# Clearing four accumulator planes and loading a table ahead of an edge loop, and feeding its products from PSUM

## The edit

Four of the six planes are cleared, and an exponential is taken once, before ScalarE enters the loop; the other two planes stay at the ends of steps 3 and 4. From the third group on, VectorE copies the 12 numbers for each partition that a group's unit vectors take into a spare corner of PSUM at the head of a step, once `turn_sums` of TensorE's step k-1 has come, and the products read them there. `norms` moves ahead of the products.

```diff
--- before.py
+++ after.py
@@ -317,10 +317,10 @@
                 s.ring = ring
                 s.gathered = [sem(f"{tag}gathered{i}") for i in range(ring)]
                 (s.idx, s.prod, s.dot, s.zt_ps, s.zt_sb, s.f_ps, s.o0, s.hid, s.hid_ps, s.hid_t, s.scores, s.neg_top,
-                 s.exp, s.hot, s.norm, s.coef, s.eo, s.sel, s.scattered, s.added, s.turn_heads, s.turn_sums) = (
+                 s.exp, s.hot, s.norm, s.coef, s.eo, s.sel, s.scattered, s.added, s.turn_heads, s.turn_sums, s.units) = (
                     sem(tag + n) for n in ("idx", "prod", "dot", "zt_ps", "zt_sb", "f_ps", "o0", "hid", "hid_ps", "hid_t",
                                            "scores", "neg_top", "exp", "hot", "norm", "coef", "eo", "sel", "scattered",
-                                           "added", "turn_heads", "turn_sums"))
+                                           "added", "turn_heads", "turn_sums", "units"))
 
         main, wide = GroupSems("", RING), GroupSems("wide_", 1)
         loc_ready, agg_final = sem("loc_ready"), sem("agg_final")
@@ -411,6 +411,10 @@
         def coef_ps(s):
 
             return ps3[:, s, 384:384 + TG * 5].rearrange("p (t k) -> p t k", k=5)
+
+        def unit_ps(s):
+
+            return ps3[:, s, 444:444 + TG * 3].rearrange("p (t m) -> p t m", m=3)
 
         def iota_ps(s):
 
@@ -1140,14 +1144,25 @@
             def copy_hid_of(s):
                 return act.activation(hid_t[:, s, :, :].rearrange("p c e -> p (c e)"), ps1[:, 1, 0:TG // 2 * 128], ACT.Copy)
 
+            def clear_plane(q):
+
+                act.activation(agg[:, q, :], zero[:, 0:1].to_broadcast([128, NW]), ACT.Copy).then_inc(agg_zeroed, 1)
+
             def clear(i, k):
 
-                if isinstance(i, int) and 0 <= k < 6:
-                    if k == 4:
-                        act.wait_ge(kv_ready, 1)
-                    act.activation(agg[:, k, :], zero[:, 0:1].to_broadcast([128, NW]), ACT.Copy).then_inc(agg_zeroed, 1)
-
+                if isinstance(i, int) and k in LATE_PLANES:
+                    act.wait_ge(kv_ready, 1)
+                    clear_plane(LATE_PLANES[k])
+
+            LATE_PLANES = {3: 4, 4: 5}
             act.wait_ge(xn_written, 16 * 2 * NB)
+            clear_plane(0)
+            clear_plane(1)
+            act.activation(ln_fin[:, 3, 0:1], zero[0:P, 0:1], ACT.Exp)
+            for q, batches in ((2, 3), (3, NB)):
+                for k in (0, 1):
+                    act.wait_ge(head_ready[k], batches)
+                clear_plane(q)
             for k in (0, 1):
                 act.wait_ge(head_used[k], NB)
 
@@ -1158,7 +1173,7 @@
                 exps(i, k - 2)
                 if k + AHEAD >= RING and (k + AHEAD) % HALF == 0:
                     stage_idx(i, k + AHEAD)
-                clear(i, k + 1)
+                clear(i, k)
 
             steps(act, step, -1, FIRST, TURNS, G + 2)
 
@@ -1424,10 +1439,27 @@
                 dve.wait_ge(main.gathered[s], 16 * TG * (i + o // RING + 1))
                 if not isinstance(i, int) or o >= 1:
                     dve.wait_ge(main.dot, RING * i + o)
-                products_of(s, RING * i + o).then_inc(main.prod, 1)
-
-            def products_of(s, g):
-                r = edge_r[:, bass.ds(TG * g, TG), :].unsqueeze(2).to_broadcast([128, TG, M, 3])
+                if not isinstance(i, int) or o >= 2:
+                    dve.wait_ge(main.units, RING * i + o - 1)
+                    products_of(s, unit_ps((o + 1) % 2)).then_inc(main.prod, 1)
+                else:
+                    products_of(s, edge_r[:, TG * o:TG * o + TG, :]).then_inc(main.prod, 1)
+
+            def units(i, o):
+
+                if not group(i, o) or isinstance(i, int) and o < 2:
+                    return
+                g = RING * i + o
+                if isinstance(i, int) and o == 2:
+                    dve.wait_ge(rows_ready, 1)
+                if not isinstance(i, int) or o >= 7:
+                    dve.wait_ge(main.turn_sums, g)
+                if not isinstance(i, int) or o >= 4:
+                    dve.wait_ge(main.prod, g - 1)
+                dve.tensor_copy(unit_ps((o + 1) % 2), edge_r[:, bass.ds(TG * g, TG), :]).then_inc(main.units, 1)
+
+            def products_of(s, units_of):
+                r = units_of.unsqueeze(2).to_broadcast([128, TG, M, 3])
                 return dve.tensor_tensor(prod[:, :, :, :], xg[:, s, :, 128:320].rearrange("p t (u m) -> p t u m", m=3), r,
                                          ALU.mult)
 
@@ -1605,8 +1637,9 @@
                 dve.tensor_tensor(row, row, mixed[:, :], ALU.add).then_inc(mix_added, 1)
 
             def step(i, k):
+                units(i, k + 2)
+                norms(i, k - 3)
                 products(i, k + 2)
-                norms(i, k - 3)
                 dots(i, k + 2)
                 inverses(i, k - 3)
                 hots(i, k - 3)
@@ -1632,7 +1665,7 @@
                 dve.wait_ge(wide.added, 1)
                 with dve.Fori(0, G) as g:
                     dve.wait_ge(wide.gathered[0], 16 * TG * (g + 1))
-                    products_of(0, g).then_inc(wide.prod, 1)
+                    products_of(0, edge_r[:, bass.ds(TG * g, TG), :]).then_inc(wide.prod, 1)
                     dve.wait_ge(wide.prod, g + 1)
                     dve.tensor_reduce(xg[:, 0, :, 0:M], prod[:, :, :, :], AX.X, ALU.add).then_inc(wide.dot, 1)
                     r = edge_r[:, bass.ds(TG * g, TG), :]
```

## The program it belongs to

```python
r = edge_vector / (norm(edge_vector) + 1e-12)        # one unit vector (3 numbers) for each edge
sh1 = SQ3 * r
s0, s1 = _lin(x0[src], x1[src], ls0, ls1)            # gathered rows, 64 scalars and 64 vectors of 3
dot = jnp.einsum('eum,em->eu', x1, sh1) / SQ3        # inside _fctp: product with r, sum over the 3
h0, h1 = _lin(*_fctp(s0, s1, sh1, ...), lh0, lh1)
sc = jax.nn.leaky_relu(h0) @ lsc * INV_MUL
act = jax.nn.softmax(concatenate([sc, zeros]), axis=-1)
msgs = act * tp2_flat
agg = jax.ops.segment_sum(msgs, dst, num_segments=3125)
...
x = x + gnn + mix
x = x + ffn(layernorm(x))                            # top 2 of 8 experts
```

## The kernel as it stood

| | before |
|---|---|
| time, median of 3 runs (lowest to highest) | 1300.36 us (1297.69 to 1307.13) |
| profiled execution: its own time, its span | 1298.5 us, 1296.8 us |
| busy share of the span: TensorE, VectorE, ScalarE, GpSimd | 86%, 59%, 49%, 49% |
| chain that ended last, shares of the span | TensorE 74%, VectorE 8%, issue 8%, ScalarE 4% |
| 250 to 700 us, inside the loop: TensorE, VectorE, ScalarE, GpSimd busy | 396.81, 336.46, 202.27, 277.02 us |
| granted TensorE clock, 80 to 120 us and 250 to 700 us | 0.70, 0.91 |
| products (line 1431), all 104: mean, idle time of VectorE just before them | 952 ns, 1.8 us in all |

### Its profile

How to read it: one execution, slowest core, us unless ns; L and a number is a source line. 1 busy time by engine, 2 the same in 40 slices (tenths; PEclk the granted TensorE clock), 3 DMA queues, 4 the chain that set the end, 5 groups by cost and what they waited for, 6 DMA issues and landing times.

```text
span 1296.8 us, 27165 instructions
## 1 busy us (share of the span) xinstructions
PE 1108.8 (86%) x8001; PEld 1046.4 (81%) x8002; DVE 767.4 (59%) x1942; ACT 630.6 (49%) x1948; POOL 637.4 (49%) x700
## 2 busy tenths in 40 slices
PE   1467888889889888898888889769999999999993
PEld 1367788788878887898887879569999999999993
DVE  6877777777768777777777846663333333333330
ACT  4247444444435444444444448326555565656550
POOL 2573565666666656666666223023454444444441
PEclk9987998889898889898989989889999999999997
DMA  6431333232332323333223103528422222222224
GB/s 165 142 93 46 90 86 88 83 88 84 88 89 86 87 78 94 86 88 88 86 82 86 34 17 112 180 96 310 127 32 40 32 40 32 36 36 36 36 31 113
DMA packets 47378, 108.51 MB, mean 84 GB/s; under 512 B 13814, under 2 KB 24871, under 8 KB 45160
## 3 DMA queue, kind: packets, MB, share of 16 engines
q0 software_dynamic: 30720, 69.24, 21.8%
q1 hardware_dynamic: 16308, 37.47, 8.9%
q10 hardware_dynamic: 308, 1.28, 0.3%
HBM read 90.88 MB, written 20.27 MB: 86 GB/s over the span
## 4 chain that ended last, share of the span: by engine, by line
PE 74%; DVE 8%; issue 8%; ACT 4%; another core or an unknown queue 3%; DMA 1%; DVEq 1%; SPq 0%; POOL 0%; POOLq 0%; ACTq 0%
PE ps L813 20%; PE ps L961 15%; PE ps L975 15%; PE ps L741 7%; PE ps L790 4%; PE ps L726 3%; PE ps L773 2%; PE ps L864 1%; ACT e L1115 1%; PE ps L860 1%; PE ps L945 1%; PE ps L761 1%; PE ps L889 1%; PE ps L861 1%
## 5 line engine op out<-in xcount | busy, mean ns | idle before, releaser
L556 POOL DMA_INDIRECT xg<-xn_rows,idx_st x416 | 419.9, 1009 | 294.4 <-issue 108.1
L813 PE MATMUL ps<-sel,xg 128*128 128x120 f32 x2496 | 324.8, 285 | 34.1 <-issue 32.8
L813 PEld LDWEIGHTS ps<-sel,xg 128*128 128x128 f32 x2496 | 308.7, 201 | 41.3 <-issue 40.5
L961 PEld LDWEIGHTS ps<-xst,w_st 128*128 128x128 f32 x1792 | 211.3, 194 | 5.0 <-issue 2.2
L961 PE MATMUL ps<-xst,w_st 128*128 128x128 f32 x1792 | 211.8, 277 | 1.7 <-ACT ht_sb L1266 1.1
L1266 ACT ACTIVATE ht_sb<-ps,b_cur 128x128 f32<-128x128 f32 x448 | 127.7, 368 | 162.8 <-PE ps L961 162.7
L975 PE MATMUL ps<-w_sb,ht_sb 128*128 x896 | 202.8, 379 | 0.8 <-DVE y_sb L1845 0.8
L975 PEld LDWEIGHTS ps<-w_sb,ht_sb 128*128 128x128 f32 x896 | 166.7, 191 | 21.4 <-issue 1.2
L626 POOL DMA_INDIRECT sum_rows<-y_sb,put_st x56 | 109.0, 1946 | 149.8 <-DVE y_sb L1848 139.9
L741 PE MATMUL ps<-w_f,zt 128*128 128x128 f32 x832 | 132.1, 301 | 22.2 <-issue 21.5
L1115 ACT ACTIVATE e<-ps,neg_top 128x65 f32<-128x65 f32 x416 | 125.8, 326 | 38.2 <-DVE neg_top L1452 29.3
(11 more groups left out here) (271 smaller groups left out, 1420.1 us busy)
## 6 DMA issues: line engine op xcount, KB each, us to landing
w_sb<-in_L_ffn_W SPq DMA_DIRECT2D x16, 1024.0 KB
xg<-xn_rows,idx_st POOLq DMA_INDIRECT x416
x_sb<-in_x SPq DMA_DIRECT2D x5, 560.0 KB
xn_rows<-xn_sb SPq DMA_DIRECT2D x5, 560.0 KB
xn_t<-xn_rows SPq DMA_DIRECT2D x25, 112.0 KB
expert_in_rows<-xf_sb SPq DMA_DIRECT2D x12, 224.0 KB
sum_rows<-x_sb SPq DMA_DIRECT2D x12, 224.0 KB
out<-sum_rows SPq DMA_DIRECT2D x3, 560.0 KB
```

The costliest lines, as they stand in the source:

```text
L556: pool.indirect_dma_start(xg[:, s, tt, M:M + D], None, xn_dram, bass.IndirectOffsetOnAxis(ap=idx_st[:, s, tt:tt + 1], axis=0)).then_inc(ma ...
L813: mm = pe.matmul(ps3[:, s, col:col + n], xg[:, r, tt, lhs0:lhs0 + 128], sel[:, s, lo:lo + n], start=(tt == 0), stop=(tt == TG - 1))
L961: mm = pe.matmul(h_of(c), w1_st[:, s, kc, c, :], xst[:, s, kc, :], start=(kc == 0), stop=(kc == 1))
```

## On the chip

New time over old: 1.0202, so slower.

The changed kernel takes 1329.74 us (median of 10 runs, 1325.95 to 1332.93) against 1304.01 us (10 runs) for the kernel before: a ratio of 1.0202, 95% interval 1.0178 to 1.0226. On two other chips, beside the kernel before, the same kernel gave 1.0123 (1.0067 to 1.0179) and 1.0168 (1.0122 to 1.0214).

What follows compares the result with a forecast made beforehand. The prediction took TensorE and VectorE as nearly balanced in the loop, with TensorE holding 74% of the chain. It summed 1300 - 5 (start) + 8 (copy and lost head start) = 1303 us, range 1286 to 1319 us.

Steps and rivals of the forecast that it cites:

- relieving GpSimd of an SBUF operand: GpSimd's gathers in the loop: buys nothing, since the products hardly ever waited for the gather, 1.8 us in all.
- The start: ScalarE's first steps: four clears of 2.85 us and one table load of 1.28 us taken out, about 5 us saved.
- a later entry: ScalarE ahead of the loop: it enters the loop later, which takes 1.5 us off the saving.
- The copy and the lost head start: VectorE's loop: 0.16 us copy, products behind the norms' wait; 0.16 + 0.5 us in 10 to 15 of 104 steps, about 8 us lost.
- The slack: VectorE in the loop: room in many steps, not in all, for the copy and the later products, by the 1.14 us lag.
- VectorE's lag, 1.14 us: Loop step: 1.14 us between TensorE's end of step and the next products, taken as VectorE's room.
- 0.5 us by which VectorE falls behind in each step: Undisturbed loop step: TensorE's transposes return after 4.88 us, the products after 5.35 us, so VectorE lags about 0.5 us.
- the largest share of the chain: Loop: TensorE holds 74% of the chain, as it stalls or runs at a lower clock while VectorE catches up.
- its worst case: Loop: VectorE binds every step with 0.2 us more, giving 1316 us.

## Review

### Why the prediction was wrong

**The main cause.** Most of the loss came in with the place from which the products read their unit vectors, PSUM in place of SBUF. With copy, wait and order as changed and only that operand and its copy moved to SBUF, the kernel took 1.0039 times the kernel before (1321.32 us beside 1316.61 us); with the operand in PSUM, 1.0123 times on the same chip (1334.78 us). So about a third of the loss on that chip, some 5 us, comes with the copy, its wait and the new order, and two thirds with the operand's place. (The first of these kernels clears the planes inside the loop as before; moving the clears alone gave 0.9996.) On the chip where the change cost 2.0% the parts were not measured one by one.

How the operand's place costs time is only known in part, and whether the copy's write to PSUM or the products' read from it does so was not separated. VectorE's products are no longer than before (median 954 ns from PSUM, 959 ns from the copy in SBUF, 951 ns in the kernel before), but GpSimd's gathers beside them are shorter, 963 against 1048 ns. With added clears on GpSimd that slowed the pace of the gathers, and the operand still in PSUM, the kernel took 1327.58 us, beside 1335.20 us for the changed kernel and 1314.73 us for the kernel before on that chip: about a third of the loss went back, and 12.9 us stayed. For those the cause is open.

In the traces, TensorE waits for the reductions of the products at its transposes: 18.9 and 20.4 us in two profiles of the changed kernel, 4.3 us with the operand in SBUF, none in the kernel before (130 to 750 us). These waits are a sign and not a measure of the loss: a third profile of the changed kernel, 1332.8 us long, had 12.0 us, and the kernel with slowed gathers, 1321.5 us long, had 23.4 us. The sum of all waits of TensorE in that window goes better with the span: 77.1 us before (span 1296.8 us), 86.5 us with the gathers slowed (1321.5 us), 88.7 us with the operand in SBUF (1323.3 us), 95.1 to 99.2 us in the changed kernel (1329.7 to 1333.4 us), though on different chips.

**A term was missing.** The prediction said that relieving GpSimd of an SBUF operand buys nothing here, because the products hardly waited for gathers. It did buy nothing: the gathers became shorter, 1009 to 963 ns, and the kernel no faster. But the prediction then entered the PSUM operand at no cost, without a reason, and so had no term for the largest effect of the change: 13.5 us by the medians on the chip where the operand's place was changed. This is the step that failed.

**The start was credited with 5 us; it saved none that could be measured.** The clears and the table load ahead of the loop alone gave 0.9996 times the kernel before (0.9969 to 1.0023, where 5 us would be 0.996). The prediction took ScalarE's copies as what the first steps wait for, from clears that ended just as copies began. In the profile after, ScalarE was done at 83.6 us and then waited 3.23 us for TensorE, whose work ahead of the first transposes was held up for 3.83 us: there the clears were not what the first step waited for. The first copy of the changed kernel came at 86.84 us, 4.5 us later than before, where the prediction had taken off 1.5 us for a later entry:

```profile
82.33 0.60 ACT L1087 ACTIVATE zt<-ps 128x512 f32<-128x512 f32 x1 [11.13 <-PE ps L726]
```

That line is of the kernel before. Kernels that kept the clears in the loop also came to this copy late in their profiles (84.92 to 93.15 us), so how much of the delay the change brings is open.

**The copy and the lost head start were priced at 8 us; together they cost about 5 us.** The prediction counted 8 us for the copy and for the products moving behind TensorE's end of step. Copy, wait and order together, with the operand in SBUF, took 1.0039 times the kernel before (1.0007 to 1.0070). Neither alone was clear of noise: with the norms ahead of the products and nothing else, the kernel took 1314.04 us beside 1313.81 us, and the copy alone, in SBUF, took 1.0029 times (0.9992 to 1.0067).

**The slack was read off the wrong rows.** The prediction measured VectorE's lag, 1.14 us, from the recorded end of TensorE's transposes. But other engines acted on that end only later. The same step of the kernel before shows it:

```profile
461.01 0.60 ACT L1087 ACTIVATE zt<-ps 128x512 f32<-128x512 f32 x1 [2.08 <-remote]
461.10 0.16 DVE L1478 SCALAR_TENSOR_TENSOR norm<-e,exp_sum 128x4 f32<-128x4 f32 x1 [0.15 <-remote]
```

The transposes are recorded to 458.85 us; ScalarE's copy of their result, idle for 2.08 us, and VectorE's norms both start only at about 461.0 us. The products of that step, at 459.99 us, were not 1.14 us late: they ran 1 us ahead of the signal. The order alone cost nothing that could be measured even so. With copy, wait and PSUM operand together, the reductions came late after two kinds of wait of VectorE at the copy. 13.8 of the 20.4 us in the profile after follow hold-ups of 2.7 to 3.2 us for which the profile shows no cause, seven in that window, about one in each pass of the loop; most of the rest follows waits of 0.6 to 1.3 us for TensorE's signal. But the kernels with the copy in SBUF had such hold-ups too (14.4 us in 5 with wait and order as changed, 19.6 us in 7 for the copy alone), and there TensorE waited only 4.3 and 4.1 us for the reductions. Why it waits longer with the operand in PSUM stays open.

The prediction's 0.5 us by which VectorE falls behind in each step was also read from one step that is not typical. In that step of 5.35 us VectorE also added the rows of the mix (0.42 us), which it does in three steps of ten, and stood idle for 0.19 us; undisturbed steps without that addition run from product to product in 4.74 us, a little less than the 4.88 us of TensorE.

**What held.** TensorE still has the largest share of the chain that ended last (61%), and the copy with its wait and the new order cost a little, as forecast. The prediction leaned to the slower side, by 3 us, but without the term that did most of it; its worst case, 1316 us with VectorE binding every step, still lay below the measurement.

### What to carry to other kernels

That the instruction which reads it takes as long as before does not make a move of an operand to PSUM free: in this loop, on one chip, the kernel lost 1.2% with the operand in PSUM where the same copy, wait and order lost 0.4% with it in SBUF. Before taking load off an engine, look for who waits for that engine; here VectorE had stood idle 1.8 us in all ahead of 104 products. And in a pipelined loop measure slack from where the consumers of a signal start, not from the recorded end of the producer, and over many steps rather than one.

### What the runs showed of the hardware

A product with both operands in SBUF holds up GpSimd's gather beside it. In the kernel before, a gather that began 0.32 us after a product took 1.46 us, while undisturbed ones took 0.94 us:

```profile
454.96 1.46 POOL L556 DMA_INDIRECT xg<-xn_rows,idx_st  x1 [1.98 <-PE ps L726]
...
456.72 0.94 POOL L556 DMA_INDIRECT xg<-xn_rows,idx_st  x1 [0.30 <-issue]
```

With the operand in PSUM the mean fell from 1009 to 963 ns; with copy, wait and order as changed but the operand in SBUF it was 1048 ns. The Trainium skill, page "SBUF — State Buffer", section "SBUF: two separate sides", says that a VectorE instruction with two SBUF inputs and a GpSimd instruction that reads SBUF exclude each other on a shared port pair, the later one blocking fully. For a gather that begins during a product the trace agrees (1.46 against 0.94 us); a product held up by a gather it does not show, as the longest of the 104 products took 1017 ns.

TensorE is held up, with no cause in the profile, in episodes of several us. In the profile after, one runs from 431.4 to 436.4 us in the scatter; the gathers issued back to back until 434.7 us, and TensorE's matmuls came 0.7 to 1.4 us apart until shortly after:

```profile
432.09 0.26 PE L817 MATMUL ps<-sel,xg 128*128 128x120 f32 x1 [0.69 <-issue]
433.51 0.26 PE L817 MATMUL ps<-sel,xg 128*128 128x120 f32 x1 [1.15 <-issue]
434.24 0.26 PE L817 MATMUL ps<-sel,xg 128*128 128x120 f32 x1 [0.46 <-issue]
434.96 0.55 PE L817 MATMUL ps<-sel,xg 128*128 128x120 f32 x1 [0.46 <-issue]
436.36 0.79 PE L817 MATMUL ps<-sel,xg 128*128 128x120 f32 x3 [0.85 <-issue]
```

```profile
433.75 0.96 POOL L560 DMA_INDIRECT xg<-xn_rows,idx_st  x1 [0.30 <-issue]
438.78 0.95 POOL L560 DMA_INDIRECT xg<-xn_rows,idx_st  x1 [4.07 <-PE ps L730]
```

That the gathers cause such an episode is not shown. With the gathers slowed by two clears in each group, the hold-ups moved from the scatter to the projection, so the pace of the gathers at least bears on where they fall (in the scatter 34.5 and 29.7 us in two profiles of the changed kernel, 8.7 us with the slower gathers).

Every kernel whose VectorE loop has the added copy moved 56 or 57 packets on one of the instruction queues, where the kernels without it moved 21. VectorE's hold-ups without a cause in the profile, 130 to 750 us, came to 14.4 to 20.9 us at the copy in those with it, and to 0.9 to 11.5 us at the norms in those without. The page's queue row after and before:

```profile
q14 instruction: 57, 0.47, 0.1%
```

```profile
q14 instruction: 21, 0.17, 0.0%
```

The Trainium skill, page "Runtime: NRT & Kernel Launch", section "Instruction fetch mechanics", says that a taken branch whose target is out of the loaded window stops an engine until it is fetched; the queue's packets would fit such fetches, but no run shows that VectorE's hold-ups are this, and the kernel before had 11.5 us of them with 21 packets.
